# First attention: the next q head in three pieces, k transposed earlier, and the negated scale in the copy of k

### What is the reference?

```python
def _L1_attn_ref(hidden_states, w_qkv, w_o):
    D, NH, NKV = 128, 32, 8
    G = NH // NKV
    scale = D ** (-0.5)
    qkv = hidden_states @ w_qkv
    q, k, v = ...                       # split into heads
    scores = jnp.einsum('bqhgd,bkhd->bhgqk', q, k) * scale
    sqrt_dist = jnp.sqrt(jnp.maximum(rel, 0).astype(jnp.float32))   # rel = query - key position
    bias = -slopes[:, :, None, None] * sqrt_dist
    bias = jnp.where(rel[None, None] >= 0, bias, -jnp.inf)
    attn = jax.nn.softmax(scores + bias[None], axis=-1)
    out = jnp.einsum('bhgqk,bkhd->bqhgd', attn, v).reshape(B, S, NH * D)
    return out @ w_o
```

### Which lines change?

The query head that a step projects comes in three pieces: slice 0 ahead of the transposes of the probabilities, slices 1 and 2 between the transposes and the weighted sum, slice 3 behind the weighted sum. The transpose of the next key moves from behind the weighted sum to just behind the transposes of the probabilities, and ScalarE's copy of it moves with it in ScalarE's queue. That copy also multiplies by minus the scale; the bias table is negated and loses its factor, so the row maximum becomes a row minimum that the exponentials take as it is, and VectorE's scaling of the maximum goes.

```diff
-    bias = -slopes[None, :, None] * root[:, None, :] * np.float32(HD ** 0.5)
-    return np.where(rel[:, None, :] >= 0, bias, NEG)...
+    bias = slopes[None, :, None] * root[:, None, :]
+    return np.where(rel[:, None, :] >= 0, bias, -NEG)...
...
             # TensorE, step1(i)
+                n = i + 1 + GH
+                if 3 <= i and n < ITEMS:
+                    project_q_head(n, (0,))
+                elif i == ITEMS - 3:
+                    project_q(0, (0,))
                 turn_probs1(i)
-                n = i + 1 + GH
+                if i + 1 < ITEMS:
+                    turn_k1(i + 1)
                 if i == 0:
                     ffn_out(B - 1, 5)
                 elif i < 3:
                     project_q_head(2 * i + 2)
                 elif n < ITEMS:
-                    project_q_head(n, (0, 1))
+                    project_q_head(n, (1, 2))
                 elif i == ITEMS - 3:
-                    project_q(0, (0, 1))
+                    project_q(0, (1, 2))
...
                 weigh1(i)
-                if i + 1 < ITEMS:
-                    turn_k1(i + 1)
                 if i == 0:
                     last_conv()
                 elif i < 3:
                     project_q_head(2 * i + 3)
                 elif n < ITEMS:
-                    project_q_head(n, (2, 3))
+                    project_q_head(n, (3,))
                 elif i == ITEMS - 3:
-                    project_q(0, (2, 3))
+                    project_q(0, (3,))
...
             # VectorE, softmax_max1(i)
-                ch.link(dve.tensor_reduce(m1, heads(pr1(i), GH), AX, ALU.max))
-                dve.tensor_scalar(nm1, m1, -float(HD) ** -0.5, None, ALU.mult).then_inc(a1_max, 1)
+                dve.tensor_reduce(nm1, heads(pr1(i), GH), AX, ALU.min).then_inc(a1_max, 1)
...
             # ScalarE
-                act.activation(kT1[:, n % 2, :], bank(3, P), ACT.Copy).then_inc(a1_kTc, 1)
+                act.activation(kT1[:, n % 2, :], bank(3, P), ACT.Copy, scale=-float(HD) ** -0.5).then_inc(a1_kTc, 1)
...
                     op = act.activation(pr1(i)[:, h * P:(h + 1) * P], pr1(i)[:, h * P:(h + 1) * P], ACT.Exp,
-                                        bias=nm1[:, h:h + 1], scale=float(HD) ** -0.5, accum_out=rs1[:, h:h + 1])
+                                        bias=nm1[:, h:h + 1], scale=-1.0, accum_out=rs1[:, h:h + 1])
...
             # ScalarE, step1(i)
                 hi_of_probs1(i)
+                if i + 1 < ITEMS:
+                    kT_copy1(i + 1)
...
                 hi_of_o1(i)
-                if i + 1 < ITEMS:
-                    kT_copy1(i + 1)
```

More of the change, by code:

```diff
@@ L92, in alibi_constants @@
     root = np.sqrt(np.maximum(rel, 0).astype(np.float32))
-    bias = -slopes[None, :, None] * root[:, None, :] * np.float32(HD ** 0.5)
-    return np.where(rel[:, None, :] >= 0, bias, NEG).astype(np.float32).reshape(P, G * GH * P)
+    bias = slopes[None, :, None] * root[:, None, :]
+    return np.where(rel[:, None, :] >= 0, bias, -NEG).astype(np.float32).reshape(P, G * GH * P)
 class Chain:
@@ L1100, in build @@
         QPARTS = KT + 1
-        nm1, rs1, ri1, m1 = (sm1[:, GH * i:GH * (i + 1)] for i in range(4))
+        nm1, rs1, ri1 = (sm1[:, GH * i:GH * (i + 1)] for i in range(3))
         kn1, kT1 = (pr2[:, 3, a:a + 2 * P].rearrange("p (s n) -> p s n", s=2) for a in (0, 2 * P))
```

### What did one profiled run look like?

How to read it: one execution, slowest core, us unless ns; L and a number is a source line. 1 busy time by engine, 2 the same in 40 slices (tenths; PEclk the granted TensorE clock), 3 DMA queues, 4 the chain that set the end, 5 groups by cost and what they waited for, 6 DMA issues and landing times.

```text
span 2254.9 us, 35438 instructions
## 1 busy us (share of the span) xinstructions
PE 2077.0 (92%) x12280; PEld 1714.2 (76%) x12280; DVE 1571.3 (70%) x3479; ACT 1306.1 (58%) x3765; POOL 792.3 (35%) x779
## 2 busy tenths in 40 slices
PE   6999877999999999889999999999999999999744
PEld 5777656777777777678888888888888888888621
DVE  5676744555545555558888888888888888887787
ACT  3676743444444444446777776777767777677521
POOL 4100005000000000036656666566665666656231
PEclk9999989999999999989999999999999999999955
DMA  8101101100100110111121111211112111120100
GB/s 278 48 25 43 48 1 66 47 29 20 48 28 20 47 48 1 52 42 49 32 76 31 58 50 33 75 30 59 49 33 76 30 58 50 33 67 29 33 10 28
DMA packets 39362, 106.03 MB, mean 47 GB/s; under 512 B 10242, under 2 KB 15618, under 8 KB 34834
## 3 DMA queue, kind: packets, MB, share of 16 engines
q1 hardware_dynamic: 22802, 70.17, 8.8%
q0 software_dynamic: 16384, 33.59, 4.9%
HBM read 101.63 MB, written 2.10 MB: 46 GB/s over the span
## 4 chain that ended last, share of the span: by engine, by line
PE 75%; DVE 15%; ACT 7%; issue 2%; DMA 0%; POOL 0%; DVEq 0%; SPq 0%; ACTq 0%; POOLq 0%
PE PS L1429 9%; PE PS L1213 8%; PE PS L1441 8%; PE PS L1338 7%; PE PS L1396 7%; PE PS L1414 5%; ACT pr L1800 5%; PE PS L1352 4%; PE PS L1399 3%; PE PS L1258 3%; PE PS L1241 3%; PE PS L344 2%; DVE pr L1518 2%; PE PS L1248 2%; DVE pr L1510 2%; DVE sm L1512 2%
## 5 line engine op out<-in xcount | busy, mean ns | idle before, releaser
L2007 POOL DMA_INDIRECT kcache<-in_kcache,rows x256 | 250.7, 979 | 590.5 <-DVE x_res L1523 519.9
L1659 DVE CUSTOM_DVE_ANT_0 pr<-PS,ffn_weights,sm 128x640 f32<-128x640 f32 x256 | 225.4, 885 | 134.0 <-PE PS L1399 134.0
L2015 POOL DMA_INDIRECT vcache<-in_vcache,rows x256 | 259.3, 1013 | 145.2 <-PE PS L1241 69.7
L1927 ACT ACTIVATE pr<-pr,sm 128x640 f32<-128x640 f32 x256 | 212.9, 832 | 43.7 <-DVE sm L1659 43.7
L1675 DVE TENSOR_TENSOR prT_lo<-PS,prT_hi 128x512 fp32r<-128x512 f32 x320 | 210.1, 687 | 34.5 <-ACT prT_hi L1938 27.2
L1938 ACT ACTIVATE prT_hi<-PS 128x512 fp32r<-128x512 f32 x320 | 178.5, 597 | 61.5 <-PE PS L1414 61.5
L2021 POOL TENSOR_TENSOR vcached_lo<-vcache,vcached_hi 128x512 fp32r<-128x512 f32 x64 | 83.3, 1302 | 275.1 <-ACT vcached_hi L1910 275.1
L1414 PE MATMUL PS<-consts,pr 128*128 128x128 f32 x1280 | 173.1, 273 | 6.2 <-DVE prT_lo L1675 6.2
L1414 PEld LDWEIGHTS PS<-consts,pr 128*128 128x128 f32 x1280 | 149.8, 141 | 31.2 <-DVE prT_lo L1675 8.5
L1800 ACT ACTIVATE pr<-pr,sm 128x128 f32<-128x128 f32 x256 | 99.8, 391 | 118.7 <-DVE sm L1513 118.7
L1396 PE MATMUL PS<-kT_lo,qT_hi 128*128 128x320 f32 x512 | 154.0, 309 | 0.0
(11 more groups left out here) (310 smaller groups left out, 6299.5 us busy)
## 6 DMA issues: line engine op xcount, KB each, us to landing
arena<-in_wqkv SPq DMA_DIRECT2D x16, 1536.0 KB, 6.9
arena<-in_wo SPq DMA_DIRECT2D x16, 1024.0 KB, 5.8
arena<-in_wcT SPq DMA_DIRECT2D x8, 1024.0 KB, 5.8
kcache<-in_kcache,rows POOLq DMA_INDIRECT x256
vcache<-in_vcache,rows POOLq DMA_INDIRECT x256
arena<-in_xT SPq DMA_DIRECT2D x8, 256.0 KB, 6.5
x_res<-in_x SPq DMA_DIRECT2D x1, 2048.0 KB, 14.4
ffn_weights<-in_alibi SPq DMA_DIRECT2D x2, 1024.0 KB, 6.8
```

Source lines behind the costliest of these rows:

```text
L1659: dve.tensor_tensor_reduce(pr2[:, h, :].rearrange("p (a n) -> p a n", a=2), PS[:, SCORE_BANK[h]:SCORE_BANK[h] + 2, 0:HALF], keymask[:, b, ...
L1927: act.activation(pr2[:, h, :], pr2[:, h, :], ACT.Exp, bias=nm2[:, h:h + 1], scale=-1.0, accum_out=rs2[:, h:h + 1]).then_inc(a2_ex, 1)
L2007: pool.indirect_dma_start(out=kcache[:, c, :], out_offset=None, in_=T["kcache"], in_offset=bass.IndirectOffsetOnAxis(ap=rows[:, g, b, c:c ...
L2015: pool.indirect_dma_start(out=vcache[:, c, :], out_offset=None, in_=T["vcache"], in_offset=bass.IndirectOffsetOnAxis(ap=rows[:, g, b, c:c ...
```

### How long did it take before?

| | before |
|---|---|
| time, median of 3 runs | 2264.84 us (2261.53 to 2267.4) |
| the profiled execution: its time / its span | 2256.67 us / 2254.9 us |
| TensorE matmul busy, of the span | 2077.0 us (92%) |
| VectorE / ScalarE / GpSimd busy | 1571.3 / 1306.1 / 792.3 us |
| first attention: first and last bias addition of the 64 steps start at | 338.0 and 989.2 us |
| 385 to 945 us: TensorE / VectorE / ScalarE busy of 560 us | 545.70 / 302.79 / 257.33 us |
| 385 to 945 us: granted clock of TensorE | 1.00 of full speed |
| scores of two successive steps, in the chain of waits, start at | 701.01 and 710.84 us |

### Faster or slower?

New time over old: 0.9826, so faster.

| | before | after |
|---|---|---|
| time, median of 4 runs | 2263.19 us | 2225.24 us |
| ratio after / before, 95% interval | | 0.9826 [0.981, 0.9842] |
| profiled execution: time / span | 2256.67 / 2254.9 us | 2225.66 / 2223.6 us |
| bias addition of step 3 to that of step 56 | 524.12 us | 494.04 us |
| median distance of bias additions there | 9.83 us | 9.27 us |

What follows compares the result with a forecast made beforehand. TensorE was taken to bound the first attention, standing still twice per step. 57 steps x 0.47 us (26.8 us) plus 1.4 us in the other seven, 28 us off 2264.84, gave 2237 us; 8 chances in 10 for 2229 to 2247 us.

Steps and rivals of the forecast that it cites:

- the first gap: TensorE's 0.36 us standstill per step between output projection and probability transposes; claimed to close completely.
- the shorter softmax chain: Scaling of the maximum leaves the chain: probabilities about 0.2 us sooner; about 0.2 us saved in each of seven steps, 1.4 us.
- spare time of 0.5 us: Ahead of the probability transposes: 0.70 us of q products and probabilities 0.2 us sooner close the gap with some 0.5 us spare.
- 0.47 us per step: Saving claimed in each of 57 steps (3 to 58, and 61): 0.36 + 0.11 us from TensorE's two gaps, 26.8 us.
- The way from transposes to weighted sum: Chain of transposes, hi copy, lo subtraction before the weighted sum; claimed to take 2.07 us whatever TensorE does meanwhile.
- The moved transpose of k: Between transposes and weighted sum; claimed to fill 0.11 us of the 0.19 us gap, leaving some 0.08 us.
- The way feared most: q piece ahead of the transposes itself waits, for weights or ScalarE, delaying probabilities 0.7 us per step: 13 us more, 2278 us.

### Why was the prediction too small?

**The cause.** TensorE stood still twice in nearly every one of the 64 steps of this stage, and the change closes the larger gap: 0.36 us ahead of the transposes of the probabilities are gone in seven steps of eight, because the 0.69 us of the first q piece now stand there and the probabilities are ready by then. This works only together with the early transpose of k. With the three q pieces and the moved scale, but the transpose of k behind the weighted sum as before, the kernel took 2261.97 us, a ratio of 0.9979 to the kernel before; with k early as well 2225.24 us, a ratio of 0.9826. Behind the weighted sum only three q products are left; with k late its copy ended later than they did, and the next scores waited about 0.25 us for it in nearly every step. Without the pieces (k early, scale moved) the kernel took 2237.01 us. So two of the three parts, the pieces and the early k, make the result: without the third, the scaling of the maximum back on VectorE, it took 2225.56 us.

**Right: the first gap.** The forecast was that 0.36 us go, by start times on TensorE and not by its idle time. The Trainium skill, "Perfetto Trace Analysis", section "Tensor Engine Instruction (MATMUL, LD_WEIGHTS)", says that the end of a matmul in the profile is an estimate; the rows agree, since products that start 0.23 us apart are listed at 0.40 us each. Read by the idle time in brackets the gap would have been 0.19 us. After the change output projection to transposes takes 3.49 us, the 2.80 us of the projection and the 0.69 us of the piece, with nothing between. One step in eight is an exception that the forecast did not have: VectorE's split of the output weights delays the bias addition there, 0.35 us of the gap stay, and the step takes 9.71 us from scores to scores in place of 9.27. The Trainium skill, "TensorE: Matmul & The Clock Gate", section "Step-by-step: what each phase is for", has it that matmuls keep their program order and only weight loads are pulled ahead; the trace agrees: before, TensorE could have gone on at 705.95 us, but q products that waited for nothing stood behind the transposes (706.31 us) and started at 706.72 us.

**Right: the shorter softmax chain is hidden in the regular steps.** The forecast took no gain from it in the regular steps beyond a spare time of 0.5 us, and the trace has that spare time: the normalised probabilities end 0.57 us before the transposes start, where transposes that wait for them start 0.06 us after. In the whole change a step takes 9.27 us with the scaling gone and 9.26 with it kept; only the one step in eight still gains (9.71 against 9.91 us). Alone it gave 0.21 us per step, because then it is the gap ahead of the transposes that it shortens. The gains of the two ways to close one gap don't add.

**Wrong: 0.47 us per step, measured 0.57.** Between steps 3 and 56 the trace is 30.1 us shorter; 53 steps at 0.47 us are 24.9 us. Three small terms make the difference, two of which the forecast's sum had at nothing. The way from transposes to weighted sum was said to take 2.07 us whatever TensorE does; it takes 2.07 us in the kernels in which the transposes start out of a wait, and 2.01 to 2.02 us in those in which they follow a q piece at once: 0.06 us. The products for k and v take 1.47 us where they took 1.50, and 1.45 to 1.47 in all kernels with an early k against 1.49 to 1.50 in those without: 0.03 us, for which no run here shows a reason. The moved transpose of k is worth 0.12 us and not 0.11: its own 0.03 us from start to start, and 0.09 us since the first wide product after a transpose is followed at 0.32 us where others are at 0.23 (691.13 to 691.45 us in a step of the changed kernel), which now happens once less in a step. The early k alone confirms this size: weighted sum to scores fell from 2.30 to 2.18 us.

**Wrong: the end of the stage.** Over the last seven steps, 56 to 62, the forecast's terms come to 0.47 us in the four with q pieces (56, 57, 58 and 61) and 0.2 us for the softmax chain in the other three, 2.5 us; the steps became 6.7 us shorter (79.76 to 73.10). Two things were wrong, and the table separates them from the granted clock, which is no longer 1.00 from step 60 on. It has the time from scores to scores, with TensorE's granted clock of that stretch in brackets (1.00 is the upper of its two levels; lower figures are means over a stretch):

| kernel | step 59 | step 60 | step 61 | step 62 |
|---|---|---|---|---|
| before | 10.02 us (1.00) | 12.46 us (0.83) | 13.02 us (0.77) | 13.17 us (0.88) |
| before, with the scale moved alone | 10.01 us (1.00) | 14.06 us (0.75) | 12.06 us (0.86) | 13.17 us (0.82) |
| before, with the early k alone | 8.92 us (1.00) | 11.28 us (0.87) | 12.12 us (0.84) | 12.07 us (0.86) |
| the whole change | 8.91 us (1.00) | 11.28 us (0.89) | 11.71 us (0.82) | 12.06 us (0.90) |

The softmax chain gives nothing in steps 59 and 62: there ScalarE has to wait for the transposes of the next attention's input and copy them before it comes to the exponentials, so a shorter row maximum changes nothing. In step 59 after the change the row minimum ended at 911.49 us, the copy started at 911.82 and the exponentials at 912.32. In that step the normalisation ended 4.82 us after the start of the bias addition with the scaling gone and with it kept; in regular steps it is 4.03 and 4.24 us.

The early k is worth 1.1 us in each of these two steps, alone as in the whole change, and not 0.11 us. In step 59 all four kernels ran at a granted clock of 1.00, and in step 62 the times go with the place of k and not with the clock. In step 60 it shows too, but that step follows the clock as well, and in step 61 what the clock gives was not separated from what the q pieces give. In steps with no q behind the weighted sum, nothing hides the way of k. Timeline of before, just ahead of the scores of step 60:

```profile
947.14 0.40 PE L1258 MATMUL PS<-prT_hi,vown_lo 128*128 128x512 f32 x1
...
947.38 0.27 PE L1233 MATMUL PS<-consts,pr 128*128 128x128 f32 x1
947.58 0.60 ACT L1811 ACTIVATE oT_hi<-PS 128x512 fp32r<-128x512 f32 x1 [1.79 <-PE PS L1258]
948.07 0.27 ACT L1795 ACTIVATE pr<-PS 128x128 f32<-128x128 f32 x1
...
948.44 0.79 PE L1241 MATMUL PS<-pr,qT_odd 128*128 128x128 f32 x5 [0.79 <-issue]
```

and the same place after the change:

```profile
916.14 0.27 ACT L1798 ACTIVATE pr<-PS 128x128 f32<-128x128 f32 x1
...
917.59 0.39 PE L1258 MATMUL PS<-prT_hi,vown_lo 128*128 128x512 f32 x1
...
917.82 0.94 PE L1241 MATMUL PS<-pr,qT_odd 128*128 128x128 f32 x7
```

Before, TensorE idles 0.79 us between the transpose of k and the scores (the profile calls it issue; the copy of k on ScalarE, line 1795, is what ends in it, 948.07 to 948.34, and the scores start 0.10 us later, as they do after the late copy with three q pieces). After, the copy ended at 916.41, before the weighted sum began, and the scores follow the weighted sum at 0.23 us. This chain could be read in the trace of before: transpose of k, high part of the output, copy of k, scores. The forecast priced the transpose of k only by the 0.11 us that TensorE spends on it, and not by where its copy stands in ScalarE's queue. That is the step that failed at the end of the stage, and it is also why the forecast could not say that the pieces need the early k.

**The sum.** From first to last bias addition 37.6 us are gone: 0.8 in the first three steps, 30.1 in the next 53, 6.7 in the last seven. The forecast's sum for the same steps is 28.0 us (0.6, 24.9 and 2.5): 5.2 us are missing in the regular steps and 4.2 us at the end. The way feared most, a q piece that itself waits, did not happen: in the 55 steps between 380 and 900 us it starts 0.22 to 0.24 us after the last product of the output projection.

**Open.** With k early and the scale moved but q in two halves the last seven steps took 76.30 us, 3.2 us more than with the whole change. The four that project q account for 1.6 us. The other 1.6 us are step 60: 12.90 us at a granted clock of 0.77 against 11.28 us at 0.89. Steps 59 and 62 are the same within 0.01 us. TensorE waits in step 59, ahead of the lower clock: 0.36, 1.41 and 0.79 us in the kernel before, 0.36 and 1.30 us after the change. But why the clock of step 60 differs between the kernels, from 0.73 to 0.99, no run here settles, so the part of the 6.7 us that it makes stays open.

### What carries over to other kernels?

Before filling a gap in one place, follow each operand that the work behind it needs, through the queues of the other engines: taking three products from behind the weighted sum would have exposed the copy of k, and it cost 11.4 us to have the pieces without the early k (2261.97 against 2250.61 us, the scale moved in both). Size gaps on a pipelined engine by start times of neighbours, not by listed idle time. Two ways to close the same gap give their gain once, so undoing one of them may show nothing (2225.56 us with the scaling of the maximum put back against 2225.24 us), though alone it took the kernel to 0.9936 of its time.

### What did the runs show of the hardware?

The four transposes of the probabilities are listed at 0.66 us when TensorE had waited before them and at 0.60 us when they followed a matmul at once. By start times it is the same: after the change the transpose behind them starts 0.50 us after them out of a wait (821.37 to 821.87 us) and 0.43 us in a stream (690.67 to 691.10 us). A wide product that follows a transpose is followed by its neighbour at 0.32 us in place of 0.23 us. So in this stage taking a wait out of the stream saved about 0.06 us more than the wait itself.
